# Three of four one-hot products of the row table move from VectorE to GpSimd

## The diff under test

For the quarters 0, 1 and 2, GpSimd multiplies `tile_is` by `row_code`. DVE signals `tiles_ready` behind each quarter's `tile_is` and goes straight on to the next quarter's `lanes1h`. DVE keeps the product of quarter 3. TensorE waits for `tiles_ready` and `rows_given` in the quarters 0 to 2 and for `onehots` in quarter 3. The operations' sizes stay as they were: 128x480 16-bit elements. GpSimd does them after it has made `entry`, the gate weights in three parts.

```diff
+GIVEN = 3
...
             nc.gpsimd.tensor_copy(entry[:, 2, :], gw_2[:]).then_inc(entry_ready, 1)
+            for q in range(GIVEN):
+                r = slice(q * TABLE_STEP, (q + 1) * TABLE_STEP)
+                pool.wait_ge(tiles_ready, q + 1)
+                nc.gpsimd.tensor_tensor(rows1h[:, r], tile_is[:, r], by_pair(row_code[:], r, TCOLS), ALU.mult).then_inc(rows_given, 1)
...
             for h in range(0, PAIRS, TABLE_STEP):
                 r = slice(h, h + TABLE_STEP)
                 nc.vector.tensor_tensor(lanes1h[:, r], lane_no[:].unsqueeze(1).broadcast_to([P, TABLE_STEP, P, PAIR]),
                                         by_pair(lane_f[:], r, P), ALU.is_equal)
-                ch.link(nc.vector.tensor_tensor(tile_is[:, r], tile_no[:].unsqueeze(1).broadcast_to([P, TABLE_STEP, TCOLS, PAIR]),
-                                                by_pair(tile_f[:], r, TCOLS), ALU.is_equal))
-                nc.vector.tensor_tensor(rows1h[:, r], tile_is[:, r], by_pair(row_code[:], r, TCOLS),
-                                        ALU.mult).then_inc(onehots, 1)
+                ins = nc.vector.tensor_tensor(tile_is[:, r], tile_no[:].unsqueeze(1).broadcast_to([P, TABLE_STEP, TCOLS, PAIR]),
+                                              by_pair(tile_f[:], r, TCOLS), ALU.is_equal)
+                if h < GIVEN * TABLE_STEP:
+                    ins.then_inc(tiles_ready, 1)
+                else:
+                    ch.link(ins)
+                    nc.vector.tensor_tensor(rows1h[:, r], tile_is[:, r], by_pair(row_code[:], r, TCOLS),
+                                            ALU.mult).then_inc(onehots, 1)
...
                 if n % (PAIR * TABLE_STEP) == 0:
                     if n:
                         keep_hot(HOT_QUARTER)
-                    pe.wait_ge(onehots, r // TABLE_STEP + 1)
+                    if r // TABLE_STEP < GIVEN:
+                        pe.wait_ge(tiles_ready, r // TABLE_STEP + 1)
+                        pe.wait_ge(rows_given, r // TABLE_STEP + 1)
+                    else:
+                        pe.wait_ge(onehots, 1)
                 ins = mm(TB[:, 0:TCOLS], lanes1h[:, r, :, s], rows1h[:, r, :, s], n == 0, n == K * TT - 1)
```

More of the change, by code:

```diff
@@ L292, in build @@
         vo_ready = sem("vo_ready")
+        tiles_ready, rows_given = sem("tiles_ready"), sem("rows_given")
         first_rstd, first_xn = sem("first_rstd"), sem("first_xn")
@@ L304, in build, with by_pair @@
         TOP = [S[:, 2 * m:2 * m + 2] for m in range(M2)]
+        def by_pair(ap, pairs, cols):
+            return ap.rearrange("p (r s) -> p r s", s=PAIR)[:, pairs].unsqueeze(2).broadcast_to([P, pairs.stop - pairs.start, cols, PAIR])
         def apart(eng):
@@ L966, in _ @@
             ch.wait()
-            def by_pair(ap, pairs, cols):
-                return ap.rearrange("p (r s) -> p r s", s=PAIR)[:, pairs].unsqueeze(2).broadcast_to([P, pairs.stop - pairs.start, cols, PAIR])
             for h in range(0, PAIRS, TABLE_STEP):
```

## What the kernel has to compute

```python
xt = x.reshape(-1, dim)                                  # 2048 x 256
scores = jnp.einsum('td,ed->te', xt, gate_w)
probs = jax.nn.softmax(scores, axis=-1)
expert_weights, expert_indices = jax.lax.top_k(probs, TOP_K)
expert_weights = expert_weights / expert_weights.sum(-1, keepdims=True)
x1 = jax.nn.silu(jnp.einsum('ti,eoi->teo', xt, w1))
x3 = jnp.einsum('ti,eoi->teo', xt, w3)
expert_outs = jnp.einsum('teo,eio->tei', x1 * x3, w2)
sel = jnp.take_along_axis(expert_outs, expert_indices[:, :, None], axis=1)
out = jnp.einsum('tai,ta->ti', sel, expert_weights)
```

## Baseline

| What | Value |
|---|---|
| measured, median of three | 489.78 us |
| profiled execution's own time | 487.64 us |
| its span in the trace | 485.9 us |
| PE (TensorE matmul) busy | 448.3 us, 92% |
| PEld (weight load) busy | 395.0 us, 81% |
| DVE busy | 295.0 us, 61% |
| ACT (ScalarE) busy | 208.6 us, 43% |
| POOL (GpSimd) busy | 275.9 us, 57% |
| chain that ended last | PE 72%, DVE 19%, issue 3% |

### Profiler output for the unedited kernel

The page is one execution under the profiler, slowest core; times in us unless marked ns, Lnnn a source line. Parts: engine busy times, 40 slices in busy tenths (PEclk is TensorE's granted clock), DMA queues, the critical chain, the costliest instruction groups (busy, mean ns, idle before and its releaser), DMA issues.

```text
span 485.9 us, 10060 instructions
## 1 busy us (share of the span) xinstructions
PE 448.3 (92%) x2879; PEld 395.0 (81%) x2880; DVE 295.0 (61%) x833; ACT 208.6 (43%) x560; POOL 275.9 (57%) x321
## 2 busy tenths in 40 slices
PE   6987999777999999999999999999999999999990
PEld 5887999765788788888878888887888888888870
DVE  2899999788764665565456545654663466344430
ACT  2245474640454454455345534553553355333320
POOL 7367874311477487478438843884786278623221
PEclk9799999889999999999999999999999999999995
DMA  7802111196385297178217831793775112111111
GB/s 236 311 6 67 67 66 65 66 168 126 72 135 119 45 144 149 33 122 170 56 22 118 166 62 22 121 167 58 108 113 121 26 22 32 33 24 25 29 22 11
DMA packets 81288, 42.77 MB, mean 88 GB/s; under 512 B 60808, under 2 KB 79120, under 8 KB 81008
## 3 DMA queue, kind: packets, MB, share of 16 engines
q1 hardware_dynamic: 73728, 32.64, 32.1%
q0 software_dynamic: 7088, 9.84, 12.0%
q10 hardware_dynamic: 448, 0.01, 0.1%
HBM read 33.30 MB, written 9.18 MB: 87 GB/s over the span
## 4 chain that ended last, share of the span: by engine, by line
PE 72%; DVE 19%; issue 3%; DMA 1%; POOL 1%; DVEq 1%; ACT 0%; SPq 0%; POOLq 0%
PE bank L1073 63%; PE bank L1070 9%; DVE st L734 2%; DVE x_sb L855 1%; DVE s_col L829 1%; DVE qT_lo L881 1%; DMA x_sb<-in_x_dram 1%; DVE p_col L874 1%; DVE v_lo L887 1%; DVE pT_lo L802 1%; DVE mv L737 1%; DVE xnT_lo L772 1%; DVE gates1h L988 1%; DVE bank L839 1%; DVE p_ratio L870 1%
## 5 line engine op out<-in xcount | busy, mean ns | idle before, releaser
L1073 PE MATMUL bank<-w_hi,xgT_hi 128*128 128x512 f32 x288 | 122.8, 426 | 4.1 <-issue 4.0
L1073 PE MATMUL bank<-w_lo,xgT_hi 128*128 128x512 f32 x288 | 114.0, 396 | 0.0
L1073 PE MATMUL bank<-w_hi,xgT_lo 128*128 128x512 f32 x288 | 113.4, 394 | 0.0
L1005 DVE TENSOR_TENSOR hid<-bank,gated 128x256 f32<-128x256 f32 x144 | 60.1, 418 | 79.8 <-ACT gated L694 79.7
L694 ACT ACTIVATE gated<-bank 128x256 f32<-128x256 f32 x144 | 55.3, 384 | 114.2 <-PE bank L1073 114.1
L572 POOL DMA_INDIRECT out_dram<-y_sb,scatter_idx x36 | 58.0, 1612 | 74.9 <-DVE y_sb L1016 56.8
L1009 DVE TENSOR_TENSOR hT_lo<-bank,hT_hi 128x256 fp32r<-128x256 f32 x144 | 59.8, 416 | 66.9 <-ACT hT_hi L698 66.9
L1073 PE MATMUL bank<-w2T_hi,hT_hi 128*128 128x256 f32 x288 | 87.0, 302 | 0.9 <-DVE hT_lo L1009 0.9
L698 ACT ACTIVATE hT_hi<-bank 128x256 fp32r<-128x256 f32 x144 | 55.0, 382 | 75.4 <-PE bank L1070 75.4
L384 POOL TENSOR_TENSOR w_lo<-wT,w_hi 128x512 fp32r<-128x512 f32 x56 | 78.4, 1716 | 10.6 <-ACT w_hi L676 10.6
L1073 PE MATMUL bank<-w2T_lo,hT_hi 128*128 128x256 f32 x288 | 81.0, 281 | 0.0
(11 more groups left out here) (215 smaller groups left out, 719.3 us busy)
## 6 DMA issues: line engine op xcount, KB each, us to landing
raw<-in_L_ffn_w_dram SPq DMA_DIRECT2D x84, 256.0 KB, 5.3
raw<-in_L_ffn_w_dram SPq DMA_DIRECT2D x3, 1024.0 KB, 6.9
out_dram<-x_sb SPq DMA_DIRECT2D x8, 256.0 KB, 2.1
normed_tokens<-xn SPq DMA_DIRECT2D x8, 256.0 KB, 2.1
x_sb<-in_x_dram SPq DMA_DIRECT2D x2, 512.0 KB, 7.1
x_sb<-in_x_dram SPq DMA_DIRECT2D x1, 1024.0 KB, 11.0
xg<-normed_tokens,gather_idx POOLq DMA_INDIRECT x36, 2.8
out_dram<-y_sb,scatter_idx POOLq DMA_INDIRECT x36, 3.9
```

Of the source, the lines that this page charges most:

```text
L1005: nc.vector.tensor_tensor(hid[q % 2][:], UP[q % 2][:, QW:2 * QW], gated[q % 2][:], ALU.mult).then_inc(hid_ready, 1)
L1073: return nc.tensor.matmul(ps, lhsT, rhs, start=start, stop=stop)
```

## Forecast, written ahead of the run

The prediction took the serial one-hot handover from VectorE to TensorE as the bound. Between taking turns (1.7 us late) and GpSimd waiting (2.3 us) it took 2.0 us: 489.8 + 2.0 = 491.8 us, range 489.3 to 494.0.

## Measured

The kernel needs nearly the same time, 0.42% more.

The changed kernel takes 491.49 us (median of 20 executions) beside 489.16 us for the kernel before (median of 20). The ratio is 1.0042, 95% interval 1.0026 to 1.0057, so the change costs about 2.0 us (1.3 to 2.8); the medians differ by 2.33 us, within that. One of the 20 executions of the changed kernel took 888.92 us, in a slow state that no trace here explains, and the ratio leaves it out.

What follows compares the result with a forecast made beforehand.

Steps and rivals of the forecast that it cites:

- This is a serial handover: Routing: VectorE builds one-hots quarter by quarter, TensorE waits for each; a microsecond here is about one of the kernel.
- Taking three products from VectorE: VectorE's one-hots: three products of 0.41 us and their short waits go, about 1.3 us freed.
- A GpSimd product takes about 1.0 us: GpSimd: 1.0 us each for 480 elements, 3.0 us in all, estimated from 1.04 us for 512 32-bit elements.
- The two engines take turns: GpSimd products alternate with VectorE's one-hot operations: 3.0 us added, 1.3 removed, fourth quarter ends 1.7 us late.
- GpSimd might be left waiting until VectorE has finished: Products wait until VectorE finishes at about 113.0 and end near 116.1; last table matmul group 2.3 us late.
- The clock: TensorE: a lower granted clock after its longer pauses would bring the time to 494 us.
- products of 1.4 us: GpSimd: products of 1.4 us in place of 1.0 would bring the time to 494 us.
- The other side: VectorE's 16-bit one-hot operations leave GpSimd's access alone; the time is then about 489.0 us.

## Afterwards

### Why the prediction was right in its total, and which of its steps were not

The forecast was 491.8 us, 2.0 us more than before, in a range of 489.3 to 494.0; measured were 491.49 us, beside 489.16 before.

Some words for what follows. In the routing VectorE makes one-hots in four quarters: in each first `lanes1h`, then `tile_is` (128x480). The product `tile_is` times `row_code` goes to TensorE, whose last group of table matmuls gives the row table (`slot_row`). Hot matmuls are extra ones that fill TensorE's pauses.

The main cause first. While GpSimd makes a product and VectorE runs an operation that reads two tiles of SBUF, one of them stands still. The three products of GpSimd held VectorE up by 0.79 us each, where 1.32 us in all had been taken from it, and that made the routing longer by 1.05 us. The longer waits of TensorE brought its clock down to 1.2 GHz for some 3 us, and that cost about 0.76 us more. The 1.05 us came again, to 0.01 us, in the profile of a second kernel with the same work on VectorE and GpSimd; the clock's share is the difference between these two profiles. Together with 0.03 us of rest this is 1.84 us in the trace, beside a measured loss of about 2.0 us (ratio 1.0042, 1.0026 to 1.0057).

**This is a serial handover, so a microsecond here is one of the kernel: held.** The row table came 1.84 us later, counted from the first one-hot of the routing, and the first expert matmul 1.84 us later as well.

**Taking three products from VectorE frees about 1.3 us: held.** With GpSimd started only when VectorE had done all its part, that part took 4.22 us in place of 5.54, which is 1.32 us.

**A GpSimd product takes about 1.0 us: held.** The estimate came from 32-bit products of 512 elements, 1.04 us. Alone, a 16-bit product of 480 elements took 0.985 us. The 1.36 us that the profile shows for it in the changed kernel holds some 0.38 us of waiting for VectorE.

**The two engines take turns: held as a mechanism, too large in its price.** The hint was one cast of 32 elements, which took 0.55 us beside a VectorE operation with two SBUF inputs and 0.21 us alone. The forecast counted all of a product's 1.0 us against VectorE, so 3.0 us added and 1.7 us net. Measured, `tile_is` grew from 0.40 to 1.19 us beside a product, so each product cost VectorE 0.79 us: 2.36 us added, 1.32 us freed, 1.05 us net. By subtraction about 0.2 us of a product's 0.985 us ran beside VectorE's work. With one product moved instead of three, the row table was 0.35 us late, a third of 1.05. With the tile and lane numbers in PSUM, so that VectorE's one-hot operations read one SBUF input only, the product took 0.99 us within a `lanes1h` that was no longer than one without it.

The Trainium skill, "SBUF — State Buffer", section "SBUF: two separate sides", describes this as an exclusive lock on a port pair, which GpSimd and a VectorE operation with two SBUF inputs share, held for the whole instruction. The traces agree on the exclusion (`tile_is` 1.19 us in place of 0.40), and with one SBUF input it was gone. By that rule taken to the letter each product, 0.985 us alone, would cost VectorE as much, an estimate; measured were 0.79.

**GpSimd might be left waiting until VectorE has finished: did not happen.** VectorE's operations stood one behind the other without a gap, and yet the product of quarter 0 took its turn between quarter 1's `lanes1h` and its `tile_is`, and the next two did the same one and two quarters later. The forecast took the middle between taking turns (1.7 us) and this (2.3 us). So half of its weight, and 0.3 us of its 2.0, rested on the alternative that didn't happen.

**The clock was in the range, not in the sum: that step missed.** The forecast named a lower granted clock only as a way to the upper end, 494 us. (The other way that it named to 494, products of 1.4 us, doesn't come out: three times 0.4 us more on its 2.0 is 3.2, so 493.0.) In the changed kernel TensorE paused for 2.7 us ahead of the first group and for 0.9 and 0.5 us ahead of the next two, and the granted clock was at 0.50 from about 116 to 119 us, where it had been 1.00. Eight table matmuls took 0.61 in place of 0.40 us and four hot ones 1.04 in place of 0.60, right ahead of the row table. With more hot matmuls ahead of the first group and in the pauses, and nothing else changed, the clock stayed at 1.00 and the row table came 0.76 us earlier. In time (490.12 us beside 491.49) that difference points the same way, but lies within the intervals.

So that the total was met this closely is luck, as its errors balance: taking turns cost 0.65 us less than forecast, 0.3 us stood for a wait of GpSimd that didn't happen, and about 0.8 us of clock were not in the sum.

**The other side, 16-bit operations of VectorE leaving GpSimd alone: refuted.** They were stretched threefold, 0.40 to 1.19 us.

Left open: why 0.2 us of a product don't count against VectorE, and what picks GpSimd when both wait; no run varied that. Nor do the times alone settle how much of the loss is the clock's; that is read from the traces.

### What to carry to other kernels

Work given from VectorE to GpSimd doesn't run free beside VectorE operations that read two tiles of SBUF: compare what a GpSimd operation holds VectorE up with what VectorE is spared. Here, for this one size, it was 0.79 us (0.2 less than the operation takes alone) against 0.44 us, so a loss each time. Where a change makes TensorE's pauses longer, price also the matmuls that follow at half clock, and look at the granted clock in windows of a microsecond, since a mean over 11 us (0.84) hides where it fell.

### What the runs showed of the hardware that I had not expected

- VectorE isn't shown idle while it is held up; the blocked operation is shown longer, 1.19 us in place of 0.40, and the list of waits has no entry for it.
- An input of VectorE's one-hot operations moved to PSUM, where it has 32 bits, made them slower by themselves: 128x480 from 0.40 to 0.65 us, 128x1024 from 0.68 to 1.21 us. GpSimd was no longer held up, but VectorE's part ended 7.32 us after its beginning, where it took 6.59 us with both inputs in SBUF. Whether PSUM or the width makes them slower, no run separates.
- 16-bit elements didn't make GpSimd faster: 0.985 us for 480 is 2.05 ns an element, and 1.041 us for 512 of 32 bits is 2.03 ns.
- GpSimd takes its turn between operations of VectorE that are queued without a gap, each time behind the one that is running.
